# The beginning of a recommender's interaction tower: two load queues, later remainders, warm-up matmuls, a lead of 10 growing to 13

### What is the reference?

```python
e = jnp.stack([tbl_0[ids[:, 0]], ..., tbl_31[ids[:, 31]]], axis=1)   # (512, 32, 32): sample, field, dim
prev, outs = e, []
for W in (filter_0, filter_1):             # (1, 32*32, 128) and (1, 32*128, 128)
    z = jnp.einsum('bhd,bmd->bhmd', e, prev).reshape(512, -1, 32)
    prev = jax.nn.relu(jnp.einsum('bpd,pn->bnd', z, W[0]))
    outs.append(prev)
h = jnp.concatenate([jnp.sum(jnp.concatenate(outs, axis=1), axis=-1), dense_ctx], axis=1)
h = jnp.maximum(h @ W_top1 + b_top1, 0.0)
h = jnp.maximum(h @ W_top2 + b_top2, 0.0)
return h @ W_top3
```

### What does the change do?

Four things are done at the beginning. Strip 0's third store and its loads of x_four and of the far tile are issued by ScalarE's queue, the rest by SyncE's, which now stores strips 1 to 3 ahead of strip 0's loads; the far tile is loaded and multiplied on 96 rows and not 128. VectorE makes w1's remainders only when tile 0 is gathered. TensorE runs five matmuls, whose result nobody reads, once strip 0 is stored. ScalarE's quads lead by 10 at the start of strip 0, and by one more every 4 units until it is 13.

```diff
--- before.py
+++ after.py
@@ -54,6 +54,10 @@
 HALF = 8
 SLOTS = 16
 LEAD = 13
+FIRST_LEAD = 10
+LEAD_STEP = 4
+WARMING = 5
+FAR_ROWS = 3 * FIELDS
 ACT_BANKS = 2
 VEC_BANKS = 4
 PIECES = 3
@@ -196,9 +200,16 @@
         W0_DMAS = 2 * SHIFTS // ST + 1
         TOP_DMAS = 7
         FOUR_DMAS = SHIFTS // ST
-        SHIFT_DMAS = 2 * SHIFTS // ST
+        SHIFT_DMAS = SHIFTS // ST + FAR_ROWS // FIELDS
         STORE_DMAS = FOLD + 1
+        HALVES = [(f2 * JOINED, f2) for f2 in range(FOLD)] + [(FIELDS, 0)]
         PART = FIELDS * MAPS // W1_PARTS
+
+        def ahead(unit):
+
+            if unit < 0:
+                return max(0, unit + 1 + FIRST_LEAD)
+            return min(UNITS, unit + 1 + min(LEAD, FIRST_LEAD + (unit + 1) // LEAD_STEP))
 
         def place(unit):
 
@@ -263,21 +274,27 @@
 
         @block.sync
         def _(sp):
-            def store_x(t, first, last, stored):
+            def store_x(t, first, last, stored, halves):
 
                 strips = x_rows[t * PER_TILE + first:t * PER_TILE + last]
                 at = strips[0, 0:1, :]
-                for row, f2 in [(f2 * JOINED, f2) for f2 in range(FOLD)] + [(FIELDS, 0)]:
+                for row, f2 in halves:
                     sp.dma_start(bass.AP(at.tensor, at.offset + row * COLS,
                                          [[ROWS, P], [(FIELDS + SHIFTS) * COLS, last - first], [1, ROWS]]),
                                  xt[:, first:last, f2 * ROWS:(f2 + 1) * ROWS]).then_inc(stored, DMA)
 
+            def load_near(a):
+                at = x_rows[a, 0:1, :]
+                for sq in range(SHIFTS // ST):
+                    rows = slice(sq * FIELDS, (sq + 1) * FIELDS)
+                    sp.dma_start(x_shift[rows, a % 2, 1:].rearrange("p t c -> p (t c)"),
+                                 bass.AP(at.tensor, at.offset + ST * sq * COLS,
+                                         [[COLS, FIELDS], [1, ST * COLS]]),
+                                 ).then_inc(shift_in[a % 2], DMA)
+
             def load_shift(a):
                 t, s = a // PER_TILE, a % 2
-                if a == 0:
-                    sp.wait_ge(first_stored, STORE_DMAS * DMA)
-                else:
-                    sp.wait_ge(x_stored, (t + 1) * STORE_DMAS * DMA)
+                sp.wait_ge(x_stored, (t + 1) * STORE_DMAS * DMA)
                 if a >= 2:
                     sp.wait_ge(z_ready, PIECES * (a - 1))
                 at = x_rows[a, 0:1, :]
@@ -285,12 +302,9 @@
                     rows = slice(sq * FIELDS, (sq + 1) * FIELDS)
                     sp.dma_start(x_four[rows, s], bass.AP(at.tensor, at.offset, [[COLS, FIELDS], [1, COLS]]),
                                  ).then_inc(four_in[s], DMA)
-                    sp.dma_start(x_shift[rows, s, 1:].rearrange("p t c -> p (t c)"),
-                                 bass.AP(at.tensor, at.offset + ST * sq * COLS,
-                                         [[COLS, FIELDS], [1, ST * COLS]]),
-                                 ).then_inc(shift_in[s], DMA)
-                for sq in range(SHIFTS // ST):
-                    rows = slice(sq * FIELDS, (sq + 1) * FIELDS)
+                load_near(a)
+                for copy in range(FAR_ROWS // FIELDS):
+                    rows = slice(copy * FIELDS, (copy + 1) * FIELDS)
                     sp.dma_start(x_shift[rows, s, FAR],
                                  bass.AP(at.tensor, at.offset + SHIFTS * COLS, [[COLS, FIELDS], [1, COLS]]),
                                  ).then_inc(shift_in[s], DMA)
@@ -325,17 +339,18 @@
                 sp.dma_start(bt1[:], b_top1.rearrange("(k p) -> p k", p=P)).then_inc(top_in, DMA)
                 sp.dma_start(bt2[:], b_top2.rearrange("(k p) -> p k", p=P)).then_inc(top_in, DMA)
             sp.wait_ge(x_copied, 1)
-            store_x(0, 0, 1, first_stored)
-            load_shift(0)
+            store_x(0, 0, 1, first_stored, HALVES[:FOLD])
             sp.wait_ge(x_copied, 2)
-            store_x(0, 1, PER_TILE, x_stored)
+            store_x(0, 1, PER_TILE, x_stored, HALVES)
+            sp.wait_ge(first_stored, STORE_DMAS * DMA)
+            load_near(0)
             load_shift(1)
             for a in range(2, STRIPS):
 
                 turn = turned_in(a - 3)
                 if turn is not None:
                     sp.wait_ge(x_copied, turn + 2)
-                    store_x(turn, 0, PER_TILE, x_stored)
+                    store_x(turn, 0, PER_TILE, x_stored, HALVES)
                 load_shift(a)
 
             sp.wait_ge(y_ready, 1)
@@ -409,8 +424,8 @@
             def step(a):
                 turn = turned_in(a)
                 for slot in range(SLOTS):
-                    j = SLOTS * a + slot + LEAD
-                    if 0 <= j < UNITS:
+                    unit = SLOTS * a + slot
+                    for j in range(ahead(unit - 1), ahead(unit)):
                         scale_quad(j)
                     if slot in XS_SLOTS and (a + 2) % PER_TILE == 0 and 0 < a + 2 < STRIPS:
                         take_xs((a + 2) // PER_TILE, XS_SLOTS.index(slot))
@@ -433,9 +448,24 @@
                 act.wait_ge(w1_in[i], DMA)
                 nc.scalar.copy(w1_hi[:, cols], w1_raw[:, cols]).then_inc(w1_high, 1)
             copy_x(0, 0, 1)
+            at = x_rows[0, 0:1, :]
+            act.wait_ge(x_copied, 1)
+            row, f2 = HALVES[FOLD]
+            act.dma_start(bass.AP(at.tensor, at.offset + row * COLS, [[ROWS, P], [1, ROWS]]),
+                          xt[:, 0, f2 * ROWS:(f2 + 1) * ROWS]).then_inc(first_stored, DMA)
             copy_x(0, 1, PER_TILE)
             for part_of in range(XS_PARTS):
                 take_xs(0, part_of)
+            act.wait_ge(first_stored, STORE_DMAS * DMA)
+            for sq in range(SHIFTS // ST):
+                rows = slice(sq * FIELDS, (sq + 1) * FIELDS)
+                act.dma_start(x_four[rows, 0], bass.AP(at.tensor, at.offset, [[COLS, FIELDS], [1, COLS]]),
+                              ).then_inc(four_in[0], DMA)
+            for copy in range(FAR_ROWS // FIELDS):
+                rows = slice(copy * FIELDS, (copy + 1) * FIELDS)
+                act.dma_start(x_shift[rows, 0, FAR],
+                              bass.AP(at.tensor, at.offset + SHIFTS * COLS, [[COLS, FIELDS], [1, COLS]]),
+                              ).then_inc(shift_in[0], DMA)
             copy_four(0)
             far_high(0)
             take_cur0(0)
@@ -459,12 +489,6 @@
 
         @block.vector
         def _(dve):
-            def multiply(tiles, shift, four):
-                copies = tiles.stop - tiles.start
-                return nc.vector.tensor_tensor(z[:, tiles], shift,
-                                               four.unsqueeze(1).to_broadcast([P, copies, COLS]),
-                                               ALU.mult)
-
             near = [slice(1, 1 + ST // 2), slice(1 + ST // 2, 1 + ST)]
 
             def product(a, piece):
@@ -476,8 +500,14 @@
                     if a >= 1:
                         dve.wait_ge(l0_done, a)
                         dve.wait_ge(far_ready, a)
-                tiles = (near[0], slice(FAR, FAR + 1), near[1])[piece]
-                multiply(tiles, x_shift[:, s, tiles], ps_four[:]).then_inc(z_ready, 1)
+                if piece == 1:
+                    nc.vector.tensor_tensor(z[0:FAR_ROWS, FAR], x_shift[0:FAR_ROWS, s, FAR], ps_four[0:FAR_ROWS],
+                                            ALU.mult).then_inc(z_ready, 1)
+                else:
+                    tiles = near[piece // 2]
+                    nc.vector.tensor_tensor(z[:, tiles], x_shift[:, s, tiles],
+                                            ps_four[:].unsqueeze(1).to_broadcast([P, ST // 2, COLS]),
+                                            ALU.mult).then_inc(z_ready, 1)
 
             def far_low(a):
                 dve.wait_ge(far_hi_ready, a + 1)
@@ -573,6 +603,7 @@
             low = slice(FIELDS, 2 * FIELDS)
             nc.vector.tensor_tensor(w0_far[low], w0_far_raw[low], w0_far[low],
                                     ALU.subtract).then_inc(w0_ready, 1)
+            dve.wait_ge(gathered[0], JOINED * DMA)
             for i in range(W1_PARTS):
                 cols = slice(i * PART, (i + 1) * PART)
                 dve.wait_ge(w1_high, i + 1)
@@ -645,8 +676,8 @@
                     unit = SLOTS * a + slot
                     if unit >= 0:
                         quad_for_vec(unit)
-                    if 0 <= unit + LEAD < UNITS:
-                        quad_for_act(unit + LEAD)
+                    for j in range(ahead(unit - 1), ahead(unit)):
+                        quad_for_act(j)
                     if a + 2 < STRIPS:
                         if slot == TURN_SLOT and turn is not None:
                             pe.wait_ge(acc0_done, a + 2)
@@ -677,6 +708,9 @@
             turn_x(0, 1, PER_TILE)
             pe.wait_ge(x_copied, 2)
             pe.wait_ge(w0_ready, 3)
+            pe.wait_ge(first_stored, STORE_DMAS * DMA)
+            for n in range(WARMING):
```

(1 more changed line is left out.)

### What did one profiled run look like?

The page is one execution under the profiler, slowest core; times in us unless marked ns, Lnnn a source line. Parts: engine busy times, 40 slices in busy tenths (PEclk is TensorE's granted clock), DMA queues, the critical chain, the costliest instruction groups (busy, mean ns, idle before and its releaser), DMA issues.

```text
span 901.8 us, 13313 instructions
## 1 busy us (share of the span) xinstructions
PE 852.0 (94%) x3452; PEld 645.2 (72%) x3452; DVE 751.7 (83%) x2296; ACT 658.4 (73%) x2199; POOL 723.6 (80%) x452
## 2 busy tenths in 40 slices
PE   0189999999999999999999999999999999999998
PEld 0047777777777777777777777777777777777863
DVE  2128999888998999888998989888999889889882
ACT  2167888777877787777777878777887778777832
POOL 6749988888888888888889888888887767787750
PEclk9999999999999999999999999999999999999999
DMA  7590342307330253306420163306411063300000
GB/s 185 119 195 4 80 107 49 73 4 160 73 74 4 55 108 73 74 3 142 92 65 12 33 130 73 74 4 129 103 46 30 19 140 71 72 0 1 1 1 0
DMA packets 42866, 60.43 MB, mean 67 GB/s; under 512 B 22564, under 2 KB 30084, under 8 KB 38693
## 3 DMA queue, kind: packets, MB, share of 16 engines
q1 hardware_dynamic: 38693, 57.47, 28.5%
q0 software_dynamic: 4096, 2.11, 1.7%
HBM read 56.39 MB, written 3.15 MB: 66 GB/s over the span
## 4 chain that ended last, share of the span: by engine, by line
PE 92%; POOL 2%; DMA 2%; SPq 1%; issue 1%; DVE 1%; ACT 1%
PE vec_sums L617 13%; PE vec_sums L618 13%; PE vec_sums L619 13%; PE act_sums L619 13%; PE act_sums L617 13%; PE act_sums L618 13%; PE ps L607 12%; POOL emb L230 2%; PE ps L611 1%; PE vec_sums L703 1%; DMA x_rows<-xt 1%; DMA x_shift<-x_rows 1%; DVE cur L535 1%; SPq L288 0%; PE ps L600 0%
## 5 line engine op out<-in xcount | busy, mean ns | idle before, releaser
L390 ACT ACTIVATE scaled<-act_sums,xs 128x128 f32<-128x128 f32 x2048 | 585.1, 370 | 173.2 <-PE act_sums L619 172.6
L535 DVE SCALAR_TENSOR_TENSOR cur<-vec_sums,xs,cur 128x128 f32<-128x128 f32 x1920 | 523.4, 344 | 36.6 <-PE vec_sums L619 35.2
L242 POOL TENSOR_TENSOR scaled<-scaled 128x1024 f32<-128x1024 f32 x192 | 460.9, 2400 | 103.2 <-ACT scaled L390 97.8
L617 PE MATMUL vec_sums<-w_lo,cur_hi 128*128 128x512 f32 x512 | 250.8, 490 | 0.4 <-DVE cur L535 0.4
L617 PE MATMUL act_sums<-w_lo,cur_hi 128*128 128x512 f32 x512 | 201.9, 394 | 2.7 <-DVE cur_lo L491 1.5
L618 PE MATMUL vec_sums<-w_hi,cur_hi 128*128 128x512 f32 x512 | 200.2, 391 | 0.0
L619 PE MATMUL vec_sums<-w_hi,cur_lo 128*128 128x512 f32 x512 | 200.1, 391 | 0.0
L619 PE MATMUL act_sums<-w_hi,cur_lo 128*128 128x512 f32 x512 | 200.0, 391 | 0.0
L618 PE MATMUL act_sums<-w_hi,cur_hi 128*128 128x512 f32 x512 | 199.7, 390 | 0.0
L230 POOL DMA_INDIRECT emb<-table,ids_sb x128 | 124.8, 975 | 34.6 <-issue 25.3
L607 PE MATMUL ps<-z,w 128*128 128x512 f32 x256 | 133.6, 605 | 15.3 <-DVE z L464 15.3
(11 more groups left out here) (62 smaller groups left out, 276.6 us busy)
## 6 DMA issues: line engine op xcount, KB each, us to landing
x_shift<-x_rows SPq DMA_DIRECT2D x128, 256.0 KB, 4.8
x_four<-x_rows SPq DMA_DIRECT2D x128, 64.0 KB, 3.8
x_shift<-x_rows SPq DMA_DIRECT2D x128, 64.0 KB, 4.8
x_rows<-xt SPq DMA_DIRECT2D x21, 128.0 KB
emb<-table,ids_sb POOLq DMA_INDIRECT x128, 2.7
scaled<-w SPq DMA_DIRECT2D x4, 512.0 KB, 7.0
wt<-W_top SPq DMA_DIRECT2D x2, 512.0 KB, 5.4
x_rows<-xt SPq DMA_DIRECT2D x3, 96.0 KB
```

Of the source, the lines that this page charges most:

```text
L242: nc.gpsimd.tensor_tensor(total, total, halves[:, n], ALU.add).then_inc(part_added, 1)
L390: last = nc.scalar.activation(scaled[:, p % 2, q, e % 2, i * MAPS:(i + 1) * MAPS], act_sums[:, j % ACT_BANKS, i * MAPS:(i + 1) * MAPS], AC ...
L535: nc.vector.scalar_tensor_tensor(out=cur1[:, c % 2, e, :], in0=vec_sums[:, unit % VEC_BANKS, i * MAPS:(i + 1) * MAPS], scalar=factor(c, QU ...
L617: nc.tensor.matmul(bank, hi, w1_lo[:, maps], start=True, stop=False)
```

### What were the times without the change?

| | |
|---|---|
| time, median of 3 runs | 904.13 us (902.3 to 904.83) |
| time of the profiled execution, and its span | 903.62 us, 901.8 us |
| busy: TensorE / VectorE / GpSimd / ScalarE | 852.0 / 751.7 / 723.6 / 658.4 us |
| chain that ended last | PE 92% of the span |
| TensorE busy, 0 to 24, 24 to 36, 36 to 40 us | 0.00, 1.10, 0.00 us |
| TensorE busy, 40 to 60 us (five stretches of 4 us) | 1.67, 4.00, 2.02, 2.89, 2.90 us |
| TensorE busy, 200 to 400 us | 200.00 us |
| granted clock, 56 to 60 us / nearly everywhere else | 0.62 / 1.00 |
| DMA, each us from 32 to 41 us | 159 to 251 GB/s, busy share 0.80 to 1.19 |

### Faster or slower?

Run time stayed within half a per cent, down by 0.22%.

The change makes the kernel about 2 us faster, where 6.3 us were forecast: 901.99 us median of 20 runs (897.70 to 903.62) against 903.25 us median of 20 runs of the kernel before; the ratio is 0.9978, 95% interval 0.9968 to 0.9988, which is 2.0 us (1.1 to 2.9); the two medians lie 1.3 us apart. The new kernel's times spread over 5.9 us, those of the kernel before over 3.2 us.

What follows compares the result with a forecast made beforehand. TensorE was taken to bound the kernel from its first sum for VectorE (68.88 us) to the last strip. Gains of 2.8 + 1.2 + 0.8 + 1.5 = 6.3 us took 904.1 to 897.8 us, range 895.0 to 900.8.

Steps and rivals of the forecast that it cites:

- the gathers: At the start, w1's remainders on VectorE slow four of tile 0's gathers; making them later gives back 2.8 us.
- the load: Strip 0's load: twelve issues on one queue become four and seven on two, bound more by bytes; 1.2 us gained.
- the lead: Strip 1's copy three quads sooner, TensorE's wait gone, three quads of 0.7 us done later; 1.5 us net kept.
- the warming: Before strip 0's products: warming ends some 3.5 us ahead of eight cold matmuls (5.83 us); 0.8 of possible 2 us.
- The way to the other side: In the strips: full DMA engines and GpSimd's late part make VectorE hold up TensorE's banks; about 908 us, slower 0.02.

### Why the change brought a third of the forecast

The measured outcome is 2.0 us (ratio 0.9978, 0.9968 to 0.9988) against a forecast of 6.3. Its main cause is that of four expected gains only that of the gathers arrived in full size. At an even clock, with TensorE's gaps filled in both kernels, the changed kernel took 896.23 us and the kernel before 898.90 us: gathers, load and lead together are worth 2.7 us, where 5.5 were forecast for them, and 2.7 is about the gathers' share alone (2.6 us at the transposes of those two traces). The load and the lead each show 0.5 to 0.6 us in traces, where 1.2 and 1.5 were forecast, and nothing that the times tell apart. The warming, as made, is not shown to be worth anything.

- **The gathers, forecast 2.8 us: right to the transposes, too large at the end.** VectorE's remainders slow the gathers beside them from 0.94 to 1.4 us and more, and moved behind them they give tile 0's transposes 2.9 us (24.95 against 27.83; 0.2 of it came before the first gather). The Trainium skill's GPSIMD Engine Reference, section 1 (Specifications), says that GpSimd shares its SBUF interfaces with VectorE, with contention when a VectorE instruction has two SBUF inputs; the trace agrees, since a gather beside a remainder, which has two, took up to 2.00 us, and one beside the products (38.21 us, one input in PSUM) 0.94 us. With this move alone in the kernel before, the time fell from 902.53 to 900.96 us (ratio 0.9987, 0.9977 to 0.9998). In its trace 0.5 us of the rest went between transposes and products, and most of what else was lost went to the clock: the cold first layer took 6.61 us and not 5.83, and 3 of 11 runs had a mean clock of 0.996 (the profiled one of them has a second fall in the tail), as only 1 of 42 runs of the kernel before had. With the clock even, 2.6 us are there at the transposes; the 2.7 us in the times there include load and lead.
- **The load, forecast 1.2 us: this step failed.** "Bytes bound it more than issue does" was right and was not carried through. The last issue comes 5.6 us sooner (30.44 against 36.05 us), and its landing takes 7.64 us instead of 4.9, while more bytes went ahead of it and beside it: strips 1 to 3's stores, and strip 1's loads, which SyncE issues from 30.14 us. The DMA engines moved 2.61 MB between the first transpose and the products, against 2.14 MB before, in nearly the same time: 13.15 us against 13.13. Over the five traces with the new loads the mean of that time is 12.90 us, against 13.38 of the three with the old, so about 0.5 us, no more than traces with the same loads differ among themselves. That these stores and loads are the reason was read from the order of the issues and from the bytes, and not tried.
- **The warming, forecast 0.8 us of a possible 2: this step failed.** The gap was seen and underrated. The five matmuls end at 34.4 us, TensorE idles for 5.0 us, and the clock falls from 2.4 to 1.2 GHz just before the first layer, which then runs slow until nearly 46 us: 6.75 us for its eight records of matmuls (6.22 in another trace with the same warming), where a start from cold takes 5.8 to 6.6 and a warm one 3.6 to 3.7. The forecast put the gap at 3.5 us and still counted a gain. Without the warming the kernel was as fast (0.9977). With 10 matmuls, so that no gap is left, it took 897.85 us (0.9948 against 0.9978), 2.7 us better, where 2 us had been called possible.
- **The lead, forecast 1.5 us net: the trade was right, its size and one part of it were not.** The forecast had TensorE's wait before strip 1's first layer go with the earlier copy of x_four. It did not go: 2.34 us against 1.87, and the clock fell in it as before. What came sooner is the work ahead of it, two quads and not five, so that this layer starts 3.97 us after the first quad instead of 7.21. The first quad for VectorE comes 3.2 us sooner after the first quad (3.7 were forecast), and the strips take 2.7 us longer after it, in every one of the four traces with the lead of 10 (818.82 to 818.88 against 816.12 to 816.20 us). The forecast counted 2.1 us of that, three quads of 0.7; 0.6 us more are small delays that no wait names. In the traces 0.5 us is left, and in the times 0.2 us (0.9978 against 0.9980 with a lead of 13), which is not told apart from nothing.
- **What the forecast left out: the clock in the tail.** In the profiled run it fell at 885 us, and the top network's first matmuls took 3.39 us instead of 1.98, 1.7 us later at the end. The changed kernel's times follow its clock: 897.7 us at 0.998 (one run), 899.1 to 900.5 at 0.996, 900.6 to 901.8 at 0.994, 902.2 to 903.6 at 0.992. Filling the gaps raised every run to 1.000 and gave 4.5 us, against 4.1 us for the kernel before, so the clock explains in sum about half a microsecond of the shortfall of 4.3, which the intervals do not tell from nothing; the load, the warming and the lead, forecast at 3.5 us together, explain most of the rest.
- **The way to the other side did not come about.** GpSimd's part did not hold up VectorE strip after strip: between the first sum for VectorE and the end of the strips TensorE took 2.7 us more in all, 2.1 of it for the three quads.

### What carries over to other kernels?

A warm-up pays only if it lasts until the real work arrives: count its end against the start of that work, at both clock levels, and fill the gap or leave it out. A gain at the beginning of a kernel that one engine bounds from then on is what remains at the end of the strips, so take starts of the same steps from both traces down to the last one; work put off is paid there, here with 2.7 us for 2.1 us of matmuls. When a load is bound by bytes, look at what is issued ahead of it and beside it rather than at how many queues issue it.

### What did the runs show of the hardware?

- The granted clock of single runs sorts their times. A step of 0.002 in the mean clock of a 901 us run stands for some 3.6 us more at 1.2 GHz (an estimate: 0.002 of 901 us, doubled), and between neighbouring steps the changed kernel's median times differ by 1.0 to 1.9 us. Of the 42 runs of the kernel before that were taken beside the experiments, 39 had a clock of 0.998, 2 had 1.000 and 1 had 0.996; the changed kernel had 0.992 in 10 of 20. The Trainium skill's TensorE: Matmul & The Clock Gate, Part 1 (What's actually happening), says that the number of matmuls that run cold differs from run to run of one kernel, with the state in which the kernel's start finds the clock's monitor; no kernel here was traced twice, but the traces fit it, with 5.83, 6.11 and 6.61 us for the same eight records from a cold start in three kernels.
- Two gaps of 0.4 and 0.7 us in the tail, among short matmuls, came before a fall from 2.4 to 1.2 GHz in three of the six profiled runs without filled gaps; with five matmuls of 0.23 us in them, and the gaps at the beginning filled too, the mean clock was 1.000 in all 14 runs. Why the profile of the kernel before, with the same tail, does not have it is left open.
- Before the first change of the clock, the profile shows 1.00 even where the spacing of the matmuls is that of the half clock: the kernel before has 1.00 from 42 to 46 us, with weight loads 0.86 us apart, as in its own stretch at 0.50 from 58 us. There the spacing is to be read, and not the clock's column.
